# A four-stage conditional block on one core: wider score products, turns on TensorE, normalisation on VectorE

### Which function is being tuned?

```
L0: per sequence one of three MLPs (nr, tsr: 128-128-128; sr: 128-256-128-128, GELU), y = x + MLP(x),
    x = layernorm(y) * gamma + beta
L1: hidden = gelu(x @ down.T + b) (32 wide); per sequence an expert: hidden @ W[id].T + b[id] + emb[id];
    x = layernorm(x + hidden @ up.T + b) * gamma + beta
L2: h = layernorm(x); Q, K, V of 16 heads of 8; scores = Q K^T / sqrt(8), causal; softmax; context; Wo;
    x1 = x + attention; x2 = x1 + gelu(layernorm(x1) @ W1 + b1) @ W2 + b2; x = x + gate * (x2 - x)
L3: U_o, V_o = gram_schmidt(U), gram_schmidt(V) (128 x 32 each); basis = U_o V_o^T;
    response = (x @ basis) @ basis.T[:, :32] @ resp_w.T + bias; x = x + strength * response
```

### Which lines change?

- `pick_experts`: ten products with 128 weight columns and the 32 columns of the whole one-hot matrix replace 264; DVE then places the values in 20 copies (`place_experts`), between Gram-Schmidt steps. ACT's copy goes.
- LayerNorms 0, 2 and 3: `apply` moves from ACT to DVE, (x - mean) * rstd in one instruction per piece; `shift` goes.
- Scores: the keys are masked instead of the queries (`mask_k`, two heads by DVE, two by ACT) and stand as (sequence, head, key). One product has a sequence's 32 queries as weights and 128 columns of masked keys: 64 products per half. The order is sequence by sequence, and within it all four `r`. The result has (sequence mod 4, query) in partitions and (sequence / 4, head, key) in columns.
- After `exps`, PE turns each score bank with four 128 x 128 transposes back into the same bank (`ex_turn`), and ACT copies it out (`evac_ex`). DVE's `turn` goes.
- Gram-Schmidt: the last root, `gs_diag` and its reduction go; the 32 norms that the steps made anyway are used, after a transpose (`gs_turn`), in three short instructions (`gs_unit`). The step's L1053 becomes another instruction form.
- All four lists are reordered. Biases are picked early, the sr branch's second half goes first, `scores(t)` is no longer split in pairs, `keys(1)` stands behind `scores(0)` on PE, and ACT's `evac_k(0)` behind `evac_h(1)`. Fillers go from 51 to 40.

The diff, cut to its core (`evac_ex` stands in ACT's part, `place_experts` and `apply` in DVE's):

```diff
             def pick_experts():
...
-                for o in range(A):
-                    for c in range(Q):
-                        mm(picked[c * A:(c + 1) * A, o * 8:(o + 1) * 8],
-                           expw[:, o * A:(o + 1) * A], view(onehot, c * Q, [(HB, NT), (1, Q)],
-                                                            rows=EX), start=True, stop=True)
...
+                for o8 in range(A // Q):
+                    mm(picked[:, B * o8:B * o8 + B], expw[:, o8 * P:(o8 + 1) * P], onehot[:],
+                       start=True, stop=True)
+                for k in range(2):
+                    i = mm(picked[:, A * 8:A * 8 + B], expbe[:, k * P:(k + 1) * P], onehot[:],
+                           start=(k == 0), stop=(k == 1))
...
-            def scores(t, pair):
+            def scores(t):
...
-                for h in (0, 2, 1, 3):
-                    pe.wait_ge(s["qm_dve" if h < 2 else "qm_act"], 2 * t + h % 2 + 1)
-                    for b in range(HB):
-                        sl = slice(b * S, (b + 1) * S)
-                        for r in pair:
-                            rows_ = slice(r * A, (r + 1) * A)
-                            i = mm(bank[t][SCORE_BANK[r]][h * S:(h + 1) * S, sl],
-                                   qm[t][rows_, h * HT + b * S:h * HT + (b + 1) * S],
-                                   k32[t][rows_, sl], start=False, stop=(b == HB - 1),
+                pe.wait_ge(s["km_dve"], t + 1)
+                pe.wait_ge(s["km_act"], t + 1)
+                for b in range(HB):
+                    c, j = divmod(b, Q)
+                    for r in range(Q):
+                        rows_ = slice(r * A, (r + 1) * A)
+                        i = mm(bank[t][SCORE_BANK[r]][j * S:(j + 1) * S, c * P:(c + 1) * P],
+                               q32[t][rows_, b * S:(b + 1) * S], km[t][rows_, b * P:(b + 1) * P],
+                               start=False, stop=(b == HB - 1), skip_group_check=True)
...
+            def ex_turn(t, r):
...
+                pe.wait_ge(s[f"ex_ready{t}"], r + 1)
+                for c in range(Q):
+                    i = nc.tensor.transpose(bank[t][SCORE_BANK[r]][:, c * P:(c + 1) * P],
+                                            ex[t][:, r * HT + c * P:r * HT + (c + 1) * P],
+                                            ident[:])
+                i.then_inc(s[f"exT_pre{t}"], 1)
...
+            def evac_ex(t, r):
+                act.wait_ge(s[f"exT_pre{t}"], r + 1)
+                nc.scalar.copy(exT[t][:, r * HT:(r + 1) * HT], bank[t][SCORE_BANK[r]][:])\
+                    .then_inc(s[f"exT_act{t}"], 1)
...
+            def place_experts(c):
...
+                for o4 in range(Q):
+                    v.tensor_copy(view(expT, o4 * 8, [(Q * 8, A // Q), (Q, NT), (1, Q)], c * A, A),
+                                  view(picked, c * Q, [(B, A // Q), (HB, NT), (1, Q)], o4 * A, A))
...
+            def apply(i, t):     
+                dve.wait_ge(ln[i]["rstd"], t + 1)
+                for c in range(Q):
+                    v.tensor_scalar(n[t][:, c * P:(c + 1) * P], source[:, c * P:(c + 1) * P],
+                                    mv[i][t][:, 2 * c:2 * c + 1], rstd[i][t][:, c:c + 1],
+                                    ALU.subtract, ALU.mult).then_inc(ln[i]["n"], 1)
...
-                v.tensor_scalar(gse[:, 2 * i:2 * i + 2], view(gw, i, [(GW - i, 2)], rows=2 * R),
-                                gsr[:, c], gsr[:, c], ALU.mult, ALU.mult)\
+                v.scalar_tensor_tensor(gse[:, 2 * i:2 * i + 2],
+                                       view(gw, i, [(GW - i, 2)], rows=2 * R), gsr[:, c],
+                                       view(gsr, i, [(0, 2)], rows=2 * R), ALU.mult, ALU.mult)\
...
+            def gs_turn():
+
+                dve.wait_ge(s["gs_w"], R)
+                v.transpose(gwT[:], gw[:, R:2 * R]).then_inc(s["gs_fin"], 1)
             def gs_unit():
+                dve.wait_ge(s["gs_n"], R)
+                v.tensor_scalar(gsl[:], gsn[:], GS_EPS, None, ALU.add).then_inc(s["gs_fin"], 1)
+                v.reciprocal(gsu[:], gsl[:]).then_inc(s["gs_fin"], 1)
...
+                v.tensor_tensor(gwn[:], gwT[:], gsu[:], ALU.mult).then_inc(s["gs_fin"], 1)
```

More of the change, by code:

```diff
@@ L616, in _ @@
+            keep_warm(bank[1][1], 3, True, (ln[0]["n"], 8))
             hT(1)
+            keep_warm(bank[1][2], 2, True, (s["aF_ready"], 2))
+            queries(1)
+            values(1)
+            scores(0)
+            keys(1)
             subtract(0, 0)
             subtract(0, 1)
+            keep_warm(bank[1][1], 2, True, (s["hF_ready"], 2))
+            scores(1)
+            ex_turn(0, 0)
             subtract(0, 2)
-            queries(1)
-            keys(1)
-            values(1)
@@ L706, in z_gelu @@
                     .then_inc(s["z_ready"], 1)
-            def evac_experts():
-                act.wait_ge(s["pick_pre"], 1)
-                nc.scalar.copy(expT[:], picked[:, 0:A * 8 + 8]).then_inc(s["expT_ready"], 1)
-            def apply(i, t):
-                source = (bank[t][1], None, a1T[t], bank[t][0])[i]
-                act.wait_ge(ln[i]["rstd"], t + 1)
-                act.wait_ge(ln[i]["nb"], t + 1)
-                for c in range(Q):
-                    sl = slice(c * P, (c + 1) * P)
-                    nc.scalar.activation(n[t][:, sl], source[:, sl], ACT.Identity,
-                                         bias=nb[i][t][:, c:c + 1], scale=rstd[i][t][:, c:c + 1])\
-                        .then_inc(ln[i]["n"], 1)
             def evac_a(t):
@@ L847, in _ @@
             exps(1, 3)
+            evac_ex(1, 0)
             evac_c(0)
-            apply(3, 0)
-            evac_c(1)
+            evac_ex(1, 1)
+            evac_ex(1, 2)
+            evac_ex(1, 3)
             evac_f(0)
@@ L854, in _ @@
             ff_gelu(0, 2)
-            apply(3, 1)
+            evac_c(1)
             ff_gelu(0, 3)
@@ L1239, in _ @@
             gs_row()
+            evac_b2()
+            gs_scale()
+            gs_update()
+            gs_row()
+            gs_scale()
+            gs_update()
+            gs_row()
+            place_experts(0)
+            gs_scale()
+            gs_update()
+            gs_row()
+            place_experts(1)
+            gs_scale()
+            gs_update()
+            gs_row()
+            place_experts(2)
+            gs_scale()
+            gs_update()
+            gs_row()
+            place_experts(3)
+            gs_scale()
+            gs_update()
+            gs_row()
+            stats(0, 0)
+            gs_scale()
+            gs_update()
+            gs_row()
+            apply(0, 0)
+            gs_scale()
+            gs_update()
+            gs_row()
+            stats(0, 1)
+            a0_up(0)
+            gs_scale()
+            gs_update()
+            hidden2(0)
+            apply(0, 1)
+            stats(1, 0)
+            a0_up(1)
+            centred(0)
+            affine1(0)
+            hidden2(1)
+            gs_row()
+            stats(2, 0)
+            stats(1, 1)
+            centred(1)
+            apply(2, 0)
+            affine1(1)
+            gs_scale()
+            stats(2, 1)
+            gs_update()
+            gs_row()
+            apply(2, 1)
+            gs_scale()
+            gs_update()
+            gs_row()
+            mask_k(0)
             gs_scale()
@@ L1248, in _ @@
             gs_row()
-            evac_b2()
+            maxima(0, 0)
+            maxima(0, 1)
+            mask_k(1)
+            maxima(0, 2)
+            maxima(0, 3)
             gs_scale()
@@ L1255, in _ @@
             gs_row()
+            maxima(1, 0)
+            maxima(1, 1)
             gs_scale()
@@ L1358, in _ @@
             gs_row()
-            shift(3, 1)
+            apply(3, 1)
+            gated(0)
+            gs_scale()
+            gs_update()
+            gs_row()
+            evac_pool(0)
             gs_scale()
```

372 lines of the change are left out of this document (136 added, 236 removed).

### Where does the old version spend its time?

How to read it: one execution, slowest core, us unless ns; L and a number is a source line. 1 busy time by engine, 2 the same in 40 slices (tenths; PEclk the granted TensorE clock), 3 DMA queues, 4 the chain that set the end, 5 groups by cost and what they waited for, 6 DMA issues and landing times.

```text
span 138.9 us, 5318 instructions
## 1 busy us (share of the span) xinstructions
PE 123.9 (89%) x2270; PEld 83.6 (60%) x2275; DVE 79.0 (57%) x391; ACT 49.7 (36%) x88; POOL 49.2 (35%) x95
## 2 busy tenths in 40 slices
PE   6998599999986974999999759998999999999990
PEld 2335432977534432979945657955746775678790
DVE  0653336375999699933159535057986748463233
ACT  0551111118160459004078900006139755322100
POOL 8633325433448867662022220001242632410000
PEclk9999755799999999655559955559999999999559
DMA  4994000000000000000000000000000000000004
GB/s 139 291 301 168 5 0 0 2 0 5 0 0 5 0 2 7 5 5 7 5 0 5 5 5 5 0 5 5 5 2 5 0 0 0 0 0 0 5 0 153
DMA packets 2403, 3.97 MB, mean 29 GB/s; under 512 B 555, under 2 KB 1323, under 8 KB 2379
## 3 DMA queue, kind: packets, MB, share of 16 engines
q1 hardware_dynamic: 1776, 3.29, 7.4%
q10 hardware_dynamic: 603, 0.33, 0.8%
HBM read 3.10 MB, written 0.52 MB: 26 GB/s over the span
## 4 chain that ended last, share of the span: by engine, by line
PE 74%; DVE 17%; issue 5%; ACT 2%; POOL 1%; DVEq 0%; ACTq 0%
PE P L443 17%; PE P L294 8%; PE P L498 5%; PE P L492 5%; PE P L338 4%; PE P L250 3%; PE P L348 3%; PE P L538 2%; DVE st L1114 2%; PE P L521 2%; PE P L273 2%; DVE exT L1185 2%; DVE gse L1053 2%; PE P L434 2%; PE P L403 2%
## 5 line engine op out<-in xcount | busy, mean ns | idle before, releaser
L872 POOL TENSOR_TENSOR gsn<-gw,half_pos 64x1 f32<-64x1 f32 x32 | 17.4, 545 | 57.2 <-DVE gw L1044 56.9
L443 PE MATMUL P<-k,qm 32*32 32x32 f32 x1024 | 24.4, 228 | 4.1 <-issue 2.3
L443 PEld LDWEIGHTS P<-k,qm 32*32 32x32 f32 x1024 | 23.7, 142 | 6.9 <-issue 6.9
L250 PE MATMUL P<-filler 128*128 128x512 bf16 x46 | 13.4, 423 | 2.0 <-DVE filler L1232 1.2
L1177 DVE TENSOR_REDUCE mx<-P 128x16 bf16<-128x512 f32 x8 | 5.2, 686 | 16.0 <-PE P L443 16.0
L1051 DVE RECIPROCAL gsr<-gsne 64x1 f32<-64x1 f32 x32 | 4.7, 148 | 14.0 <-POOL gsne L872 14.0
L1053 DVE TENSOR_SCALAR gse<-gw,gsr 64x2 f32<-64x2 f32 x32 | 11.3, 353 | 1.2
L294 PE MATMUL P<-xF,w 128*128 128x512 f32 x16 | 11.7, 833 | 0.0
L872 POOL TENSOR_TENSOR rstd<-ve,half_neg 128x4 f32<-128x4 f32 x8 | 8.3, 1043 | 4.7 <-DVE ve L1121 4.5
L765 ACT ACTIVATE ex<-P 128x512 f32<-128x512 f32 x8 | 4.4, 596 | 14.9 <-PE P L453 14.9
L250 PEld LDWEIGHTS P<-filler 128*128 128x128 bf16 x51 | 4.8, 105 | 7.0 <-issue 2.8
(11 more groups left out here) (154 smaller groups left out, 212.2 us busy)
## 6 DMA issues: line engine op xcount, KB each, us to landing
w<-in_w SPq DMA_DIRECT2D x1, 512.0 KB, 7.0
rows<-in_rows SPq DMA_DIRECT2D x1, 384.0 KB, 6.2
w<-in_w0b SPq DMA_DIRECT2D x1, 320.0 KB, 5.2
w<-in_w SPq DMA_DIRECT2D x1, 288.0 KB, 5.7
xF<-in_xFa SPq DMA_DIRECT2D x1, 256.0 KB, 2.8
xF<-in_xFb SPq DMA_DIRECT2D x1, 256.0 KB, 4.6
w<-in_w SPq DMA_DIRECT2D x1, 256.0 KB, 6.4
out_dram<-res SPq DMA_DIRECT2D x1, 256.0 KB, 2.1
```

Of the source, the lines that this page charges most:

```text
L250: mm(dst[:], filler[:, 0:P], filler[:], start=first, stop=first, skip_group_check=True)
L443: i = mm(bank[t][SCORE_BANK[r]][h * S:(h + 1) * S, sl], qm[t][rows_, h * HT + b * S:h * HT + (b + 1) * S], k32[t][rows_, sl], start=False, ...
L872: return nc.gpsimd.tensor_tensor(out, a, b, op)
```

### How long did it take before?

| | us |
|---|---|
| three runs | 141.89, 142.71 (median), 143.29 |
| profiled execution | 140.81 |
| its span, first to last instruction | 138.9 |
| PE busy / DVE / ACT / POOL within the span | 123.9 / 79.0 / 49.7 / 49.2 |
| mean granted TensorE clock | 0.826 of 2.4 GHz |

### What happened to the run time?

Change in run time: -17.4%.

The changed kernel takes 116.4 us, the median of 4 executions from 116.08 to 117.38; the kernel before, run beside it, 142.3. The ratio is 0.826, with an interval of 0.815 to 0.837: the time is 26 us shorter, and 117 us were forecast. (Executions of one version differ in their mean granted clock, here from 0.938 to 0.968; ratios leave the slower executions out, medians do not.)

The account below looks back on a forecast made before the run. PE, with 74% of the chain of waits, was taken as the bound; seven stretches plus 4.8 us ahead summed to 113.3, with 1.9 beyond the span 115.2, times 1.0135 gave 117 us against 142.3 measured before; range 111 to 127.

Parts of the forecast that it names:

- Stretch 1: PE's first product to first half's LayerNorm 1 sum: 33.6 to 26.5 us; experts gain 2.3, clock 5.0.
- Stretch 2: From that LayerNorm 1 sum to the first score product: lengthens from 17.3 to 19.8 us through DVE's list.
- a rival of 6%: DVE becomes the bound: copies uncovered, normalisations held up by POOL, Gram-Schmidt late; +7 us, 124 us, chance 6%.
- Stretches 3 and 5: The two halves' scores: 13.4 and 14.9 us become 5.3 each.
- Four at a time: Score instructions overlap in four row strips: 3.4 us a half at full clock, 6.9 at low, half way taken.
- Stretches 4 and 6: Between the halves' scores, 7.7 to 3.6 us; from second scores to first half's `x1`, 7.9 to 10.0, ACT's list the chain.
- Stretch 7: From the first half's `x1` to the end: 39.4 to 38 us, bounds 36 and 42.
- One sign of being wrong: Listed signs: score half above 9 us, clock 0.5 beyond `x1_wo(0)`, or PE's last products waiting for DVE's Gram-Schmidt.
- The clock did not stay low: Rival: clock stays low behind the scores, making scores, turns and contexts dearer; +7.4 us, 124.5 us, chance 14%.
- Two strips at a time: Rival: score products overlap only in two strips, 6.9 or 13.7 us a half; middle 131 us, chance 10%.
- One at a time: Rival: score products sharing a column strip hardly overlap, 27.5 us a half at low clock; 162 us, chance 4%.
- DVE as the bound: Rival: uncovered copies, normalisations held up by POOL and late Gram-Schmidt on DVE; +7 us, 124 us, chance 6%.

Follow-up runs that it names:

- late additions: Changed kernel with POOL's eight long pieces on `a1` moved behind the last root of LayerNorm 2, between Gram-Schmidt roots; 117.87 us, ratio 0.822.
- `one_column_strip`: Changed kernel with each half's score products ordered so that sixteen in a row share one 32-column strip, row strips still changing; 116.94 us, ratio 0.821.
- `gates_in_last_stretch`: Changed kernel with POOL's six gate pieces behind LayerNorm 3's roots and its two `a1_bo` additions behind LayerNorm 2's last root; 115.97 us, ratio 0.809.

### Why was the prediction right, and where it was not?

**Stretch 1, right.** Its sum, 33.6 less 2.3 and 5.0, is 26.3 and not the 26.5 written, which changes nothing. The experts were sized at 2.5 us and took 2.3, the clock stayed full in this execution, and DVE's 20 copies cost 4.4 us (0.22 each, 3.5 said). What they add to the stretch was not tried alone; the page gives them 3% of the chain that ended last (L1119). What the reason got wrong is the split: with small experts there are 3.4 us of low clock, not 10, and versions without them can have the same.

**Stretch 2, too short by 4.8: the step that failed.** I priced a normalisation from SBUF at 1.3 us. The trace had shown a held instruction, L1134 with 1.57 instead of 0.47, but I put this into a rival of 6% instead of into the sum. A free normalisation, four copies, is 1.1; the four held ones ahead of the mask are longer by (1.27 - 0.17) + (0.78 - 0.21) + (1.24 - 0.22) + (3.09 - 1.10) = 4.7 in all, not each of them on the path, since DVE also waits 0.67 for POOL's late root. The second item is the clock, in PE's timeline of the changed kernel:

```profile
50.44 0.33 PE L345 MATMUL P<-eye_pack,n 128*128 128x128 f32 x1 [1.01 <-DVE n L1131]
...
51.73 1.62 PE L406 MATMUL P<-hF,w 128*128 128x512 f32 x2 [0.53 <-ACT hF L729]
53.28 1.94 PE L421 MATMUL P<-w,hF 128*32 128x32 f32 x128
```

PE waits 0.8 and 1.0 us for the held copies and 0.5 for ACT; from 52.2 to 55.6 the granted clock is 0.5, and L406 and L421 take 3.56 us in all, against 2.40 with late additions, where neither the hold nor the low clock occurs and the stretch lasts 19.0 us (forecast 19.8). The two can be told apart: `one_column_strip` has the hold without the low clock and takes 23.15. So the hold with POOL's late root costs 4.1 us (23.15 - 19.03) and the low clock 1.5 (24.63 - 23.15); the hold alone did not bring the low clock. The Trainium skill, "SBUF — State Buffer", section "Who interferes with whom", states that VectorE and GpSimd share one pair of ports to SBUF that is locked for a whole instruction. The trace agrees: 1417 ns beside GpSimd's additions and 341 without, and 401 to 410 when the source is PSUM, beside an addition too.

**Stretches 3 and 5, too long by 6.4.** "Four at a time" came out, 3.0 to 3.7-fold, though not by row strips alone, which give 2.6-fold (7.0 / 2.73); the price of one was wrong. I took 0.11 us from instructions with 128 weight columns for each instruction, and a whole product in a 32 x 32 tile costs 0.109. I also took the middle between the clocks, and the clock was full. Half of 3.4 at full clock is 1.7, near the 1.9 measured. The Trainium skill, "TensorE: Matmul & The Clock Gate", section "Measured speedup vs the span model", has 3.07-fold for four row strips. On my doubled price that gave 4.5 us; on the measured 7.0 it gives an estimated 2.3. The version with one column strip at a time is the one to compare, and its 2.73 us are longer; here the measurement decides.

**Stretches 4 and 6, right** to 0.1 and 0.4 us, the second by luck: ACT's list was forecast as the chain, but in the changed kernel's chain of waits no piece of ACT stands between 64.03 and 73.60. It goes through DVE's Gram-Schmidt steps, the maxima (L1181, about a quarter of that window) and the division of the contexts (L1193), then through PE. Already the scores lie beside that chain and not in it: from 52.19 it runs through the held mask and three Gram-Schmidt steps to the maxima at 59.27.

**Stretch 7, 2.9 too long.** It was to lose 1.4 and grew by 1.5, at the same mean clock of 0.91. The shortened Gram-Schmidt step does save: L1050 has 256 ns on average against 353. But leaving out all steps gains 1.5 here, so little was to be had. One sign of being wrong did appear: the chain runs through Gram-Schmidt steps about 2.0 us apart up to 100.0 and from their end to the last products. Without the steps the stretch takes 39.36, as long as before (39.35); the 1.4 forecast as a gain is missing even then. Which of the turns, copies and contexts that came in cost how much was not tried apart and stays open; the low clock of the last products (3.19 us) costs both kernels alike.

**The rivals.** The clock did not stay low: 1.00 in stretches 3 to 6, with 24 turning instructions of L456 in them. The rule of the Trainium skill that transposes do not count as work for the clock ("TensorE: Matmul & The Clock Gate", Part 4, "PE-mode transpose") did not bring it about; those turns lie between other products, and no run shows turns alone. Two strips at a time is ruled out by 1.9 us a half. One at a time would have been 162; the version that forces it takes 138, not slower than before, because the price was doubled there too. DVE as the bound holds in the shares of the chain; as a price it fails in the test: without Gram-Schmidt 3.0 us, not 7. Its one true part is the hold by POOL, 4.1 us ahead of the scores.

### What carries over to other kernels?

Before costing tiled products, find one product alone in the trace, in the same tile shape and all its instructions together, and only then divide by the overlap; a doubled unit price had passed here because two errors cancelled. When work is moved to VectorE from SBUF, lay GpSimd's timeline beside the place: here each long GpSimd addition over SBUF held a VectorE scaling, masking or Gram-Schmidt instruction for up to its full length, though not the statistics, and shifting it helped only where VectorE read PSUM or waited. Before a difference is put down to a change, compare the granted clock of the two profiled executions stretch by stretch. A long chain share of an engine is not its worth; take the work out and see what remains.

### What did the runs show of the hardware?

- 32 x 32 tiles: a float32 product with 128 columns takes 0.109 us alone at full clock and 0.213 at low; with row and column strips both changing 14.8 ns per instruction, with row strips (and banks) alone 21.3 (2.73 us for 128).
- Instruction supply is a limit of its own: with 512 short instructions a half, 8 to 11 ns apart, PE stands still for 1.0 to 2.7 us between bursts, with no releaser but "issue", until 2.3 to 3.0 us after a 16 KB transfer of instructions has started.
- VectorE's copies from SBUF went from 341 to 1417 ns beside GpSimd's additions; those from PSUM took 401 to 410 beside one (`gates_in_last_stretch`), and statistics from SBUF stayed at 0.27 us. ScalarE's took 478 to 492 ns, beside one or not.
- The granted clock differs between executions of the same instructions: ahead of the scores it was 0.5 from 52.2 to 55.6 us in the changed kernel and 1.00 in `one_column_strip`. What is won ahead of the end can be lost in it: 70.13 against 73.64 us at the third LayerNorm, and the same span.
